# A chunked delta-rule decoder layer: the out-projection in three fp32r terms, the state update left out in each head's last step, weights split by product, the output turned in halves

### Which function is being tuned?

```python
mixed = silu(conv4(x @ w_qkv)); q, k, v = split(mixed); z = x @ w_z
q = repeat(q, 2); k = repeat(k, 2)          # a key head serves two value heads
q = l2norm(q) * 128 ** -0.5; k = l2norm(k)
def step(Sm, (q_, k_, v_, g_, b_)):         # over the 512 tokens
    Sm = Sm * exp(g_)
    delta = (v_ - k_ @ Sm) * b_
    Sm = Sm + outer(k_, delta)
    return Sm, q_ @ Sm                      # Sm: 128 x 128 for each value head
og = o * silu(z)
on = og * rsqrt(mean(og * og) + 1e-6) * norm_w
attn = on.reshape(B, S, 4096) @ w_out
x = layernorm(x + attn)                     # then two more blocks, each with its layernorm
```

### Which lines change?

- **Out-projection.** `onT` becomes `onT_hi` and `onT_lo`, w_out becomes `wout_hi` and `wout_lo`, all fp32r, and `out` takes three fp32r terms for each value head j: six matmuls of 512 columns a sequence for two fp32 ones before. ACT writes `onT_hi` from PSUM as it wrote `onT`; DVE writes `onT_lo` (a new `turn` on DVE, one scalar_tensor_tensor of 128 x 512 for each j, with PSUM and `onT_hi` as inputs).
- **By half.** `normed` counts `on` once for each j, `turn` is called for each j, and `out` for j = 0 of sequences 0 and 1 is placed before `y_part(r + 1, 1)`, for j = 1 behind it. The last `gate` is cut in two: six terms, `turn(r, 0)`, `y_part(r + 1, 0)`, six terms, `turn(r, 1)`, `x_part(r + 1, 1)`. On DVE `turn(r, 0)` stands between `x_part(r + 1, 0)` and `y_part(r + 1, 0)`, `turn(r, 1)` between `x_part(r + 1, 1)` and `y_part(r + 1, 1)`. On ACT `silu(r + 2, 1)` moves ahead of `normed`.
- **No state update in round 3.** `De`, the copy of K, PE's `update` and DVE's `update` of a head's last step are left out, with the semaphore counts changed to match (`grown`, `scaled`).
- **Order in round 0.** PE's `project(r + 2, 0)` comes before `gram`. On DVE all taps 1 come before `factors` in round 3 too, as they did in round 0.
- **Weights.** The four pieces by k are fetched at once into a larger `w_raw`, at the end of round 0; ACT and POOL split them by product (6 pieces of 128 x 512), two behind `silu(r + 2, 0)` and one behind `project(r + 2, 3)` on ACT, three behind `gate(r + 2, 1)`, all in round 1; on POOL two ahead of `factors`, four behind it. w_out's two pieces (128 x 512) come into the same `w_raw` in round 3 and are split in round 0.
- **Tiles.** `vT`, `decay` and `junk` are gone: the silu of v is written over `conv`, the decays are scanned in place in `E`, the squares of keys and queries are written over their PSUM rows.

```diff
-            if n < NS and n % NC == 0:
-                fetch_w(n // NC, 0)
-                fetch_w(n // NC, 1)
+            if 0 <= s < NS and s % NC == 0:
+                fetch_wout(s // NC)
...
+            if 0 <= r and n + 1 < NS and (n + 1) % NC == 0:
+                fetch_w((n + 1) // NC)
...
         def update(s):
+            if not grows(s):
+                return
...
-        def out(s, b):
...
-            for j in range(HJ):
-                mm = pe.matmul(banks[4 + b][:], lhsT=onT[:, j, b, :], rhs=t["wout"][:, j, :], start=j == 0, stop=j == 1)
-            mm.then_inc(on["out_proj"], 1)
+        def out(s, b, j):
...
+            pe.wait_ge(on["onT_lo"], 2 * s + (2 if b >= 2 else j + 1))
+            pe.wait_ge(on["wout_lo"], HJ * (s // NC) + j + 1)
+            for i, (p, q) in enumerate(PAIRS):
+                mm = pe.matmul(banks[4 + b][:], lhsT=t[f"onT_{p}"][:, j, b, :], rhs=t[f"wout_{q}"][:, j, :], start=i + j == 0,
+                               stop=i + j == len(PAIRS))
+            if j == 1:
+                mm.then_inc(on["out_proj"], 1)
...
+            if ahead and r % NC == 0:
+                project(r + 2, 0)
             if solve:
                 gram(r + 1)
-            if ahead:
+            if ahead and r % NC:
                 project(r + 2, 0)
...
-                gate(r + 2, 3)
-            if state:
-                turn(r)
+                gate(r + 2, 3, range(0, 6))
+            if state:
+                turn(r, 0)
             if solve:
                 y_part(r + 1, 0)
+            if ahead:
+                gate(r + 2, 3, range(6, 12))
+            if state:
+                turn(r, 1)
+            if solve:
                 x_part(r + 1, 1)
             if state:
-                out(r, 0)
+                out(r, 0, 0)
+                out(r, 1, 0)
             if solve:
                 y_part(r + 1, 1)
             if state:
-                out(r, 1)
+                out(r, 0, 1)
+                out(r, 1, 1)
...
+                if r % NC == 0:
+                    split_wout(r // NC, 0)
+                    split_wout(r // NC, 1)
             if ahead:
                 silu(r + 2, 0)
+            if fresh:
+                split(r + 3, 0)
+                split(r + 3, 1)
...
                 gate(r + 2, 0)
+                silu(r + 2, 1)
             if state:
                 normed(r)
             if ahead:
-                silu(r + 2, 1)
                 silu(r + 2, 2)
             if state:
                 turn(r)
             if ahead:
                 gate(r + 2, 1)
             if fresh:
-                split(r + 3, 0)
+                split(r + 3, 3)
+                split(r + 3, 4)
+                split(r + 3, 5)
...
+        def turn(s, j):
+            hi_j, lo_j = (t[name][:, j].rearrange("p b s -> p (b s)") for name in ("onT_hi", "onT_lo"))
+            dve.wait_ge(on["onT_hi"], 2 * s + j + 1)
+            if s:
+                dve.wait_ge(on["out_proj"], 4 * s)
+            dve.scalar_tensor_tensor(out=lo_j, in0=banks[6 + j][:], scalar=t["normw"][:], in1=hi_j.bitcast(F32), op0=ALU.mult,
+                                     op1=ALU.subtract).then_inc(on["onT_lo"], 1)
...
+                turn_T(r + 1, 0)
                 x_part(r + 1, 0)
+            if state:
+                turn(r, 0)
+            if solve:
                 y_part(r + 1, 0)
+                turn_T(r + 1, 1)
                 x_part(r + 1, 1)
+            if state:
+                turn(r, 1)
+            if solve:
                 y_part(r + 1, 1)
...
+            if state and r % NC == 0:
+                split_wout(r // NC, 0)
+                split_wout(r // NC, 1)
+            if fresh:
+                split(r + 3, 0)
+                split(r + 3, 1)
+            if ahead:
+                after(r + 2, 2)
+                after(r + 2, 3)
             if state:
                 factors(r)
             if fresh:
-                for k in range(KT):
-                    split(r + 3, k)
+                for j in range(2, 6):
+                    split(r + 3, j)
```

More of the change, by code:

```diff
@@ L277, in sync, with fetch_w, fetch_wout @@
     def sync(sp):
[L278 to L281, removed]
[L283 to L291 removed]
+        def fetch_w(h):
+            if h:
+                sp.wait_ge(on["w_lo"], 6 * h)
+                sp.wait_ge(on["wout_lo"], HJ * h)
+            for k in range(KT):
+                sp.dma_start(t["w_raw"][:, k], a["w_proj"][h, :, k]).then_inc(on["d_w"], 16)
+        def fetch_wout(h):
+            sp.wait_ge(on["w_lo"], 6 * (h + 1))
+            for j in range(HJ):
+                sp.dma_start(wout_raw[:, j], a["w_out"][h, :, j]).then_inc(on["d_wout"], 16)
+        fetch_w(0)
+        for r in range(-3, NS):
+            s, p, n = r + 1, r + 2, r + 3
+            if 0 <= s < NS and s % NC == 0:
+                fetch_wout(s // NC)
             if 0 <= p < NS and p % NC == 0:
@@ L493, in project, with gate @@
             mm.then_inc(on["proj"], 1)
-        def gate(s, b):
+        def gate(s, b, terms=range(len(TERMS))):
             half, i = divmod(b, 2)
@@ L547, in tensor @@
             if state:
-                out(r, 2)
+                out(r, 2, 0)
+                out(r, 2, 1)
             if solve:
@@ L551, in tensor @@
             if state:
-                out(r, 3)
+                out(r, 3, 0)
+                out(r, 3, 1)
     def scalar(act):
@@ L614, in delta @@
                 op.then_inc(on["Dl"], 1)
+                if not grows(s):
+                    continue
                 act.wait_ge(on["cfl"], s + 1)
@@ L644, in normed @@
                 act.wait_ge(on["on_turned"], 2 * s)
-            for u in range(8):
-                op = act.activation(R[:, u // HJ, u % HJ], O[:, u // HJ, u % HJ], ACT.Copy, scale=t["ron"][:, u:u + 1])
-            op.then_inc(on["on"], 1)
+            for j in range(HJ):
+                for b in range(B):
+                    op = act.activation(R[:, b, j], O[:, b, j], ACT.Copy, scale=t["ron"][:, HJ * b + j:HJ * b + j + 1])
+                op.then_inc(on["on"], 1)
         def turn(s):
@@ L1019, in gpsimd @@
             if ahead:
-                project(r + 2, 0)
-                project(r + 2, 1)
-                project(r + 2, 2)
-                project(r + 2, 3)
+                before(r + 2, 0)
+                after(r + 2, 0)
+                before(r + 2, 1)
+                after(r + 2, 1)
+                before(r + 2, 2)
+                before(r + 2, 3)
+            if state and r % NC == 0:
+                split_wout(r // NC, 0)
+                split_wout(r // NC, 1)
+            if fresh:
+                split(r + 3, 0)
+                split(r + 3, 1)
+            if ahead:
+                after(r + 2, 2)
+                after(r + 2, 3)
             if state:
```

166 lines of the change are left out of this document (93 added, 73 removed).

### Where does the old version spend its time?

One profiled execution on the slowest core, in us unless ns is written; L12 is line 12 of the kernel. 1 busy time (PEld: TensorE's weight loads), 2 busy tenths in 40 slices (PEclk: granted clock), 3 DMA queues, 4 the chain that ended last, 5 costly groups with the idle time before them and its releaser, 6 DMA issues. The chain is left out here.

```text
span 3338.0 us, 75945 instructions
## 1 busy us (share of the span) xinstructions
PE 3061.1 (92%) x28176; PEld 2378.9 (71%) x28176; DVE 2671.6 (80%) x6397; ACT 1857.7 (56%) x6019; POOL 567.6 (17%) x861
## 2 busy tenths in 40 slices
PE   2799999999999999999999999999999999738999
PEld 0677777777777777777777777777777777525665
DVE  5588888888787878787888888888888788679984
ACT  3365666655565555666665665656666565433332
POOL 0120111111111211121211121111111111053320
PEclk7899999999999999999999999999999999858999
DMA  5433333233333233332333332323332332020000
GB/s 211 132 94 90 98 87 104 65 97 93 99 91 99 87 93 93 99 86 84 90 90 100 90 98 87 96 84 104 88 96 71 99 93 89 12 89 23 23 13 19
DMA packets 398179, 288.22 MB, mean 86 GB/s; under 512 B 230098, under 2 KB 361298, under 8 KB 379860
## 3 DMA queue, kind: packets, MB, share of 16 engines
q1 hardware_dynamic: 397812, 283.36, 28.3%
HBM read 232.58 MB, written 50.73 MB: 85 GB/s over the span
## 5 line engine op out<-in xcount | busy, mean ns | idle before, releaser
L943 DVE SCALAR_TENSOR_TENSOR conv<-xb,convw,conv 128x512 f32<-128x512 f32 x768 | 571.9, 750 | 114.2 <-ACT conv L665 97.5
L479 PE MATMUL bank<-wout,onT 128*128 128x512 f32 x1024 | 511.2, 622 | 0.8 <-issue 0.8
L491 PE MATMUL bank<-x_hi,w_hi 128*128 128x512 f32 x1024 | 430.8, 421 | 18.8 <-POOL w_lo L1013 16.1
L491 PE MATMUL bank<-x_hi,w_lo 128*128 128x512 f32 x1024 | 401.6, 392 | 0.0
L491 PE MATMUL bank<-x_lo,w_hi 128*128 128x512 f32 x1024 | 400.1, 391 | 0.0
L661 ACT ACTIVATE xb<-bank 128x512 f32<-128x512 f32 x256 | 164.8, 644 | 365.4 <-PE bank L491 365.4
L500 PE MATMUL bank<-w_hi,x_hi 128*128 128x256 f32 x1024 | 296.3, 289 | 1.8 <-ACT conv L665 1.8
L500 PE MATMUL bank<-w_lo,x_hi 128*128 128x256 f32 x1024 | 289.5, 283 | 0.0
L500 PE MATMUL bank<-w_hi,x_lo 128*128 128x256 f32 x1024 | 289.1, 282 | 0.0
L479 PEld LDWEIGHTS bank<-wout,onT 128*128 128x128 f32 x1024 | 175.1, 190 | 140.8 <-issue 127.1
L1008 POOL COPY halo<-xb 128x12 f32<-128x12 f32 x256 | 74.4, 291 | 1120.2 <-ACT xb L661 1120.2
(11 more groups left out here) (231 smaller groups left out, 7222.5 us busy)
## 6 DMA issues: line engine op xcount, KB each, us to landing
x_hi<-x_hi_scratch SPq DMA_DIRECT2D x64, 1024.0 KB, 5.0
x_lo<-x_lo_scratch SPq DMA_DIRECT2D x64, 1024.0 KB, 8.2
decay<-decay_scratch SPq DMA_DIRECT2D x64, 512.0 KB, 5.7
M_scratch<-M SPq DMA_DIRECT2D x128, 256.0 KB, 2.3
w_raw<-in_w_proj SPq DMA_DIRECT2D x64, 384.0 KB, 4.7
Tc<-T_scratch SPq DMA_DIRECT2D x64, 128.0 KB, 2.4
wout<-in_w_out SPq DMA_DIRECT2D x16, 512.0 KB, 3.2
xT<-in_x_chunks SPq DMA_DIRECT2D x1, 4096.0 KB, 12.7
```

The costliest lines, as they stand in the source:

```text
L479: mm = pe.matmul(banks[4 + b][:], lhsT=onT[:, j, b, :], rhs=t["wout"][:, j, :], start=j == 0, stop=j == 1)
L491: mm = pe.matmul(banks[j % 2][:].rearrange("p (b t) -> p b t", b=B), lhsT=t[f"w_{p}"][:, k, j, :], rhs=t[f"x_{q}"][:, k], start=i == 0, st ...
L943: dve.scalar_tensor_tensor(out=y3, in0=xb[:, :, i:i + C], scalar=t["convw"][:, j, i:i + 1], in1=y3, op0=ALU.mult, op1=ALU.add).then_inc(on ...
```

### What were the times without the change?

| | |
|---|---|
| Median of 3 runs | 3341.63 us (3339.62 to 3345.23) |
| The profiled execution, its own time | 3339.74 us |
| Its span, first to last instruction | 3338.0 us |
| PE, PEld busy | 3061.1 us (92%), 2378.9 us (71%) |
| DVE busy | 2671.6 us (80%) |
| ACT, POOL busy | 1857.7 us (56%), 567.6 us (17%) |
| Mean granted TensorE clock | 0.969 of full speed |
| L479, the out-projection's matmuls | 511.2 us busy |
| L491, the projections' matmuls | 1232.5 us busy in three groups |
| L943, the taps | 571.9 us busy |
| L373, idle before it | 33.3 us over 64 rounds |

### What was predicted before the run?

PE (96% busy) seemed to set rounds 0, 1 and 3, with an all-engine loop 1 to 2 us behind that takes over. Rounds sum to 171.6 plus 0.2, against 174.5: -43 us over 16 heads, 3298 us; range 3215 to 3342.

### What happened to the run time?

New time over old: 0.9725, so faster.

The changed kernel takes 3252.4 us, median of four runs (3238.95 to 3255.32), against 3340.7 us for the kernel before beside it: ratio 0.9725, 95% interval 0.9697 to 0.9754, which is 88 us less. I forecast 3298, or 43 less. The sign and the range held; the size was half of what came. A second profiled execution of the same kernel, from the run "changed again", took 3264.3; where a reading hangs on which of the two is taken, both are given.

The account below looks back on a forecast made before the run.

Parts of the forecast that it names:

- PE alone: PE's own time per round after the change: 41.4 us in round 1, with the out-projection 1.4 us a round cheaper.
- The loop takes over: A loop through DVE, DRAM, ACT, POOL and PE sets the plain round: 42.4 us, against 41.4 for PE.
- The update worth nothing: Round 3: leaving out the state update saves PE 1.9 us but is off the loop, so worth nothing unless PE limits.
- The plain round (round 3): Loop links from L373 to L373 sum to 41.9 us; +0.5 for scatter of the DRAM round trip gives 42.4.
- The sum: Rounds 40.5 + 43.7 + 45.0 + 42.4 = 171.6 plus 0.2 scatter, against 174.5: -2.7 us a head, -43 us over 16 heads.
- Round 0, 40.7: Round 0: loop shortens from 41.86 by 2.2 to 39.7; w_out's splits on POOL add 0.8: 40.5, plus 0.2 scatter.
- Round 2, 45.0: POOL's last three pieces each stall a DVE copy of T and U; DVE's additions end 2.6 us late: 45.0.
- The ends: Rounds at either end taken as like the others; first weight fetch and last `out` may give 3 us more.
- The pieces of weights in round 1: Two POOL pieces beside the end of `base` and `output`: +1.0 on the loop, taps +0.3, so round 1 takes 43.7.
- The first: PE stays the limit in all rounds: 163.5 us a head, 3166 us; chance 0.25 together with an in-between 3230.
- The second: Nothing comes of it: a lower clock from more short PE waits costs 0.7 us every round, 3343 us; chance 0.08.
- The third: Slower: POOL's eight splits hold DVE up everywhere, 12.1 us a head, +75 us, 3417; a loss above 7.4; chance 0.09.

Follow-up runs that it names:

- changed again: The changed kernel measured once more with no edit, beside the kernel before: 3263.2 us, ratio 0.9732.
- the last run: Changed kernel with three edits: POOL's subtractions moved, first low part behind `y_part`, silu of product 2 behind first `onT_hi`; 3166.6 us, 0.9473 of the kernel before.
- the fp32 out-projection: Changed kernel with one fp32 matmul per sequence and half again, without DVE's low parts and POOL's w_out pieces: 3268.8 us, 0.9760 of the kernel before.
- the update back with one tap: Changed kernel with the last step's state update computed again and only one tap ahead of `factors` in round 3: 3254.4 us, 0.9739 of the kernel before.
- the silu moved on ACT: Changed kernel with ACT's silu of product 2 moved behind `onT_hi` of the first half: 3241.2 us, 0.9671 of the kernel before.
- making the pieces small: Changed kernel with POOL's last three projection-weight subtractions cut to 2 columns from the second head on: 3226.7 us, 0.9634 of the kernel before.
- the kernel with the pieces moved: Changed kernel, POOL's six subtractions moved: three in round 1 behind first `onT_hi`, three in round 2 beside M and P; 3198.4 us, 0.9567 of the kernel before.

### Why the prediction had the mechanism and half the size

**PE alone** was put at 41.4 for round 1: the last run shows 41.37. The out-projection's saving of 1.4 a round measured 1.3. The PE part holds.

**The loop takes over**: right, by the links above, by the fp32 out-projection and the update back with one tap, which would have cost 85 and 25 us or more had PE been the limit, and by the silu moved on ACT. **The update worth nothing**: right beside the three terms, but only shown after a miss of mine, since I had not read the moved taps (`early`) as part of the price of DVE. The wait of `gate` for ACT is missing from the prediction; in the changed kernel `Tc` comes later still.

**The plain round (round 3) is right.** Without M's way to its blocks, a round 3 takes 41.88 - 7.46 = 34.4 us in one execution and 42.30 - 7.83 = 34.5 in the other; the forecast has 42.4 - 7.83 = 34.6. The 0.5 for the scatter of that way is what the second execution has and 0.4 too much for the first.

**The sum** was too high: by 3.1 us a head (50 us over sixteen heads) against the profiled execution, and by 1.8 (29 us) against the second. The profiled one is 13 us below its median, so part of the larger figure is that execution's shorter DRAM trips. The second stood in a group in which the kernel before was 8 us slower as well, so it is not a pure repeat either. The step that failed is the sum of the rounds: its price for POOL's pieces, above all the +0.8 for those of w_out, and the single round that round 0 starts from; and beside it the ends, which were put at nothing:

- *Round 0, 40.7 against 39.18 and 39.38, 1.3 to 1.5 a head, the largest part.* "The two splits of w_out on POOL lie beside DVE's blocks and taps, ... +0.8": they do lie there, but round 0 is as long without them. DVE's taps of round 32 show why: they take 2.71 instead of 2.32, and `factors`, which wait 2.5 us for ACT's squares anyway, start 2.63 after the taps start.

```profile
1523.08 2.71 DVE L995 SCALAR_TENSOR_TENSOR conv<-xb,convw,conv 128x512 f32<-128x512 f32 x3
1525.71 0.16 DVE L975 TENSOR_TENSOR f<-ss,small 128x8 f32<-128x8 f32 x1
```

  The rest came of starting from round 32's 41.86: eleven of the fourteen rounds 0 before take 41.28 to 41.32, and their average is 41.49. From 41.3 the forecast's own -2.2 gives 39.1, and twelve of the fourteen after take 38.9 to 39.25.
- *Round 2, 45.0 against 44.34 and 44.52.* The three last pieces were put at 2.6; the copies lose 2.3, and making the pieces small gives 2.2 a head back.
- *Rounds 1 and 3, 43.7 and 42.4 against 43.31 and 41.88, or 43.78 and 42.30.* In the second execution both are right to 0.1; what is off in the first is nearly all the scatter of the DRAM trip, which averages 7.44 and 7.46 there where the forecast has 7.83.
- *The ends* I took as like the other rounds; beyond that they gained 7 us, or 2.5 in the second execution. The last head has it: from the end of the fourteenth window of round 3 to the last matmul of the out-projection it took 172.6 us before and takes 156.6 after (162.0 in the second), where a middle head lost 5.8. The tail after it is no shorter. What in the last head gave it stays open.

**The pieces of weights in round 1** came at the price foreseen, 1.3 us a head, but not in the parts foreseen: `output` lost 0.95 (1.0), the taps 1.05 where I put 0.3: L995 x5 takes 4.82 us beside one piece and 3.77 without. That did not lengthen the loop by as much, since it is `Xc` that it delays, and PE's wait for `Xc` and the later one for `Tc` cover each other.

**Rivals.** The first (PE stays the limit, 163.5 us a head, 3166 us) is not this kernel. That the run with three edits takes 3166.6 is in part chance: its heads take 164.1, with rounds 0 to 2 near the rival's figures (38.9, 41.8, 42.0 against 39.0, 41.4, 41.4 before its waits), but round 3 at 41.3 where the rival has 39.5. The second did not happen: 52 of the 56 rounds stand at a clock of 1.00 and four at 0.98 (54 and two at 0.96 before). The third has its mechanism confirmed and its price not. By the page "SBUF — State Buffer" of the Trainium skill, section "Who interferes with whom", a DVE instruction with two SBUF inputs contends with a GpSimd instruction that reads SBUF; the trace agrees, with 1.05 us for the taps and 0.95 for L949. But the pieces of the projection weights cost 3.4 us a head in all and those of w_out nothing, far from the 7.4 at which it would have turned into a loss.

**What the change is made of** is shown in part only. Of the 4.6 to 5.8 us that a middle head gained, rounds 0 and 2 have 2.1 to 2.3 each, and most of that stands in the run with the fp32 out-projection too. Round 3 has 1.0 to 1.4, and neither the three terms nor the update and its taps, put back alone, give it back. No run undoes the halves, the weights' new place or the order in round 0 singly.

### What carries over to other kernels?

When an engine at 96% and a loop through all engines are within a few per cent, price work by its place on the loop and not by its engine: the cheaper matmuls of this change were worth about 7 us beside the rest of it, and moving 0.75 us of DVE work by one place 28. Look for what GpSimd meets on VectorE before looking at how much it does; here moving the same subtractions, for the most part beside instructions that read PSUM, gave 54 us. Take the mean over all rounds of a kind as a baseline, since one round was off by as much as a term of the sum. And profile a kernel twice before explaining tenths of a microsecond, since two executions of this one differed by 1.3 us a head.

### What did the runs show of the hardware that I had not expected?

In the changed kernel's trace, a POOL subtraction of 128 x 512 from SBUF takes 1.28 us on average in the row of three above, and up to 1.8 elsewhere. In each of the fifteen heads in which a piece lies beside the taps, one tap takes 1.81 us and the other four of the series 0.75 each. The taps are scalar_tensor_tensor with two SBUF inputs. L846 (M), L854 (P), L1003 and L920, each with one input in PSUM, lose nothing although pieces run beside them in the kernel with the pieces moved: M's instructions there take 341 ns beside a piece and 341 without, the low parts 750. Its taps average 757 ns (778 in the changed kernel). The copy L925 still meets a piece there and takes 0.52 us in place of 0.27.
